# Transposing the normalised rows of groups 4 to 7 by DMA, with their normalisation half a step forward

### What does this kernel compute?

```python
def _layernorm(x, axis=-1, eps=1e-05):
    m = jnp.mean(x, axis=axis, keepdims=True)
    v = jnp.var(x, axis=axis, keepdims=True)
    return (x - m) / jnp.sqrt(v + eps)
...
        x_tran = jnp.matmul(x, W) + b
        weights = jnp.einsum('bsd,btd->bst', x_tran, x)
        lw = _loc_weights(steps)
        weights = jnp.exp(jnp.tanh(weights * lw))
        off_diag = 1.0 - jnp.eye(steps, dtype=weights.dtype)
        weights = weights * off_diag
        weights = weights / (jnp.sum(weights, axis=-1, keepdims=True) + EPS)
        return jnp.matmul(weights, x)
...
    x = x + _layernorm(_L0_attn_ref(_layernorm(x, axis=-1), L0_attn_W, L0_attn_b), axis=-1)
    x = x + _layernorm(_L0_ffn_ref(_layernorm(x, axis=-1), L0_ffn_gate_w, L0_ffn_w1, L0_ffn_b1, L0_ffn_w2, L0_ffn_b2), axis=-1)
```

### Which lines change?

Groups 0 to 3 are transposed by TensorE and copied by ScalarE or VectorE as before. For groups 4 to 7 SyncE issues eight DMA transposes each (four of the high rows, four of the low) from `vmat` straight to `xnTh` and `xnTl`, and TensorE waits for their landing. From step 2 on the statistics and the normalisation of a group are taken half a step forward: step 2 normalises group 3, and takes the statistics of group 4 and normalises it; steps 3 to 5 do both for group g+2. GpSimd's power for group g+1 comes ahead of the low rows of group g. The loops over the steps are written out on ScalarE and VectorE, and on GpSimd; TensorE has steps 2 and 3 written out.

```diff
@@ -204,6 +204,7 @@
         tp_ok = sem("tp_ok")
         tp_hi = sem("tp_hi")
         tp_lo = sem("tp_lo")
+        xnT_in = [sem(f"xnT_in{u}") for u in range(2)]
         xt_ok = sem("xt_ok")
         xt_hi = sem("xt_hi")
         xt_lo = sem("xt_lo")
@@ -319,6 +320,18 @@
             load_lw(1, LWCUT[1], LWCUT[2])
             load_lw(2, 0, LWCUT[0])
 
+            def xn_transposes(g, landed):
+
+                for part, lo in enumerate((0, VLO)):
+                    sp.wait_ge((vh_ok, vl_ok)[part], g + 1)
+                    for t in range(TB):
+                        sp.dma_start_transpose(bass.AP((xnTh, xnTl)[part], g * BLK + t * P, [[NB * BLK, P], [IB, KD], [1, P]]),
+                                               vtile(TB * g + t, lo, D)).then_inc(landed, 16)
+            for g in range(4, NB):
+                if g >= 6:
+                    sp.wait_ge(xnT_in[g % 2], 32 * TB * (g // 2 - 2))
+                xn_transposes(g, xnT_in[g % 2])
+
             def h_transposes(b, landed):
 
                 for buf, rows in ((xtTh, hrow_hi), (xtTl, hrow_lo)):
@@ -394,8 +407,7 @@
                 pool.tensor_tensor(rstd[:, u, :], vtmp[:, u, :], half[:, 0:TB], ALU.pow).then_inc(rstd_ok, 1)
 
 
-            def ln_x(g, u):
-                power(g, u)
+            def low_rows(g, u):
                 pool.wait_ge(vh_ok, g + 1)
                 pool.tensor_tensor(vblock(g, VLO, D), xn_f[:, u], vblock(g, 0, D),
                                    ALU.subtract).then_inc(vl_ok, 1)
@@ -404,9 +416,14 @@
             pool.wait_ge(var_ok, 1)
             pool.tensor_tensor(rstd[:, 0, halves[1]], vtmp[:, 0, halves[1]], half[:, halves[1]], ALU.pow).then_inc(rstd_ok, 1)
             power(1, 1)
-            with pool.Fori(1, NB // 2) as m:
-                for u in range(2):
-                    ln_x(2 * m + u, u)
+            power(2, 0)
+            low_rows(2, 0)
+            for g in range(3, NB):
+                if g == 3:
+                    power(3, 1)
+                if g < NB - 1:
+                    power(g + 1, (g + 1) % 2)
+                low_rows(g, g % 2)
             pool.wait_ge(vh_ok, NB)
 
             def rebuild_xn(b):
@@ -470,12 +487,13 @@
 
             def xt_product(g):
 
-                pe.wait_ge(tp_hi, g + 1)
+                if isinstance(g, int):
+                    pe.wait_ge(tp_hi, g + 1)
                 if not isinstance(g, int) or g > 0:
                     pe.wait_ge(z_ok, 2 * g)
                 for m in range(KD):
                     for i, (wp, xp) in enumerate(((Wh, xnTh), (Wl, xnTh), (Wh, xnTl))):
-                        if m == 0 and i == 2:
+                        if isinstance(g, int) and m == 0 and i == 2:
                             pe.wait_ge(tp_lo, g + 1)
                         for k in range(KD):
                             mm = pe.matmul(sc[:, 1, m, :], wp[:, k, m * P:(m + 1) * P], tr(xp, g, k, 0, IB),
@@ -511,15 +529,20 @@
                         mm.then_inc(acc_done, 1)
                 mm.then_inc(pv_ok, 1)
 
-            def block0_step(g, first=False):
-
-                if first:
-                    pe.wait_ge(z_ok, 1)
+            def block0_step(g, u=0, m=0, first=False):
+
+                if isinstance(g, int):
+                    if first:
+                        pe.wait_ge(z_ok, 1)
+                    else:
+                        transposes(g)
+                        pv(0, 2 * g - 3, 1)
+                    pe.wait_ge(tp_hi, g + 1)
+                    pe.wait_ge(tp_lo, g + 1)
                 else:
-                    transposes(g)
+                    pe.wait_ge(z_ok, 2 * g - 1)
                     pv(0, 2 * g - 3, 1)
-                pe.wait_ge(tp_hi, g + 1)
-                pe.wait_ge(tp_lo, g + 1)
+                    pe.wait_ge(xnT_in[u], 32 * TB * (m - 1))
                 scores(0, g, 0, wait_z=False)
                 xt_product(g)
                 pv(0, 2 * g - 2, 0, start=first, fresh=first)
@@ -566,8 +589,11 @@
             scores(0, 0, 1, wait_z=False)
             transposes(1)
             block0_step(1, first=True)
-            with pe.Fori(2, NB) as g:
-                block0_step(g)
+            block0_step(2)
+            block0_step(3)
+            with pe.Fori(2, NB // 2) as m:
+                for u in range(2):
+                    block0_step(2 * m + u, u, m)
             pv(0, NP - 3, 1)
             pe.wait_ge(xt_hi, KD * NB)
             pe.wait_ge(xt_lo, KD * NB)
@@ -807,28 +833,27 @@
             ins.then_inc(xn_ok, 1)
             v_hi(1, 1)
 
-            def block0_step(g, v, first=False, last=False):
+            def block0_step(g, v, first=False):
 
                 if first:
                     softexp(0, 0, fresh=True)
                     act.wait_ge(tp_ok, 3)
                     act.activation(xnTh[:, BLK:2 * BLK], tdst(1, 0), ACT.Copy).then_inc(tp_hi, 1)
-                else:
+                elif g < 4:
                     copy_xnT(g)
                 softexp(2 * g - 1, 1, fresh=first)
                 if first:
                     xt_bias(g)
-                if not last:
+                if g <= 2:
                     v_hi(g + 1, v)
                 if not first:
                     xt_bias(g)
                 softexp(2 * g, 0)
+                if 2 <= g < NB - 2:
+                    v_hi(g + 2, g % 2)
             block0_step(1, 0, first=True)
-            with act.Fori(1, NB // 2 - 1) as m:
-                for u in range(2):
-                    block0_step(2 * m + u, 1 - u)
-            block0_step(NB - 2, 1)
-            block0_step(NB - 1, 0, last=True)
+            for g in range(2, NB):
+                block0_step(g, (g + 1) % 2)
             softexp(NP - 1, 1)
             for u in range(2):
                 softexp(NP + u, u)
@@ -1114,26 +1139,29 @@
             x_stats(2, 0)
             split(0, 0, fresh=True)
 
-            def block0_step(g, v, left=2):
-
-                if left >= 1:
-                    x_norm(g + 1, v)
+            def block0_step(g):
+
+                if g <= 2:
+                    x_norm(g + 1, (g + 1) % 2)
+                elif g < NB - 2:
+                    x_stats(g + 2, g % 2)
                 weigh(0, 2 * g, 0)
-                split(2 * g - 1, 1, fresh=(isinstance(g, int) and g == 1))
+                split(2 * g - 1, 1, fresh=(g == 1))
+                if g == 2:
+                    x_stats(4, 0)
                 xt_split(g)
                 weigh(0, 2 * g + 1, 1)
-                if left >= 2:
-                    x_stats(g + 2, 1 - v)
+                if g == 1:
+                    x_stats(3, 1)
+                elif g < NB - 2:
+                    x_norm(g + 2, g % 2)
                 split(2 * g, 0)
             ve.wait_ge(x_in[3], 16)
-            block0_step(1, 0)
+            block0_step(1)
             ve.wait_ge(xrest_in, 16 * (NB - 4))
             ve.wait_ge(lw_in[1], 16)
-            with ve.Fori(1, NB // 2 - 1) as m:
-                for u in range(2):
-                    block0_step(2 * m + u, 1 - u)
-            block0_step(NB - 2, 1, left=1)
-            block0_step(NB - 1, 0, left=0)
+            for g in range(2, NB):
+                block0_step(g)
             ve.wait_ge(lw_in[2], 16)
             for jp in range(2):
                 weigh(1, jp, jp)
```

### What does the profiler show before the change?

One profiled execution on the slowest core, in us unless ns is written; L12 is line 12 of the kernel. 1 busy time (PEld: TensorE's weight loads), 2 busy tenths in 40 slices (PEclk: granted clock), 3 DMA queues, 4 the chain that ended last, 5 costly groups with the idle time before them and its releaser, 6 DMA issues.

```text
span 1067.6 us, 19804 instructions
## 1 busy us (share of the span) xinstructions
PE 1049.9 (98%) x7281; PEld 704.3 (66%) x7281; DVE 743.8 (70%) x1147; ACT 416.8 (39%) x509; POOL 86.8 (8%) x82
## 2 busy tenths in 40 slices
PE   8999999999999999999999999988999999999998
PEld 5666666666666666666666666665666666666665
DVE  8999688588578579669668768778654554554546
ACT  5656443443343343343444343335322222223221
POOL 2223001001001002002002000020000000000001
PEclk9999999999999999999999999999999999999999
DMA  9000000000000000000000000006100000000001
GB/s 313 13 0 0 1 1 20 0 0 15 5 0 7 12 0 0 20 0 0 20 0 0 20 1 1 20 1 179 41 2 19 20 0 20 20 0 20 20 1 40
DMA packets 32936, 22.61 MB, mean 21 GB/s; under 512 B 19792, under 2 KB 32400, under 8 KB 32528
## 3 DMA queue, kind: packets, MB, share of 16 engines
q1 hardware_dynamic: 32016, 22.00, 7.1%
q10 hardware_dynamic: 896, 0.30, 0.1%
HBM read 13.87 MB, written 4.23 MB: 17 GB/s over the span
## 4 chain that ended last, share of the span: by engine, by line
PE 88%; DVE 6%; issue 3%; ACT 1%; DMA 1%; POOL 0%; SPq 0%; DVEq 0%; ACTq 0%
PE sc L492 28%; PE sc L675 15%; PE acc L504 9%; PE acc L506 9%; PE acc L508 9%; PE acc L693 5%; PE acc L695 5%; PE acc L696 5%; PE sc L481 2%; DVE htot L1058 1%; DVE zbuf L986 1%; DVE ph L1003 1%; DVE pl L1005 1%; PE sc L467 1%; DMA lw<-in_L_ffn_w_dram 0%
## 5 line engine op out<-in xcount | busy, mean ns | idle before, releaser
L504 PE MATMUL acc<-vmat,ph 128*128 (+1 forms) x976 | 265.9, 272 | 2.2 <-DVE pl L1005 2.2
L776 ACT ACTIVATE zbuf<-zbuf 128x1024 f32<-128x1024 f32 x128 | 135.3, 1057 | 337.3 <-DVE zbuf L986 337.2
L506 PE MATMUL acc<-vmat,ph 128*128 (+1 forms) x976 | 266.9, 273 | 0.0
L508 PE MATMUL acc<-vmat,pl 128*128 (+1 forms) x976 | 265.2, 272 | 0.0
L986 DVE TENSOR_TENSOR zbuf<-sc,lw 128x1024 f32<-128x1024 f32 x128 | 156.6, 1223 | 148.0 <-PE sc L492 146.7
L1005 DVE TENSOR_TENSOR pl<-ebuf,ph 128x1024 f16<-128x1024 f32 x124 | 170.1, 1372 | 4.3
L880 ACT ACTIVATE ebuf<-sc,b1sel 128x512 f32<-128x512 f32 x128 | 81.0, 684 | 211.6 <-PE sc L675 211.6
L492 PE MATMUL sc<-xtTh,xnTh 128*128 (+1 forms) x508 | 151.0, 379 | 1.1 <-ACT xnTh L815 1.1
L492 PE MATMUL sc<-xtTl,xnTh 128*128 (+1 forms) x508 | 151.1, 379 | 0.0
L492 PE MATMUL sc<-xtTh,xnTl 128*128 (+1 forms) x508 | 151.1, 379 | 0.0
L675 PE MATMUL sc<-xtTh,vmat 128*128 (+1 forms) x512 | 141.5, 379 | 1.4 <-ACT vmat L869 1.4
(11 more groups left out here) (204 smaller groups left out, 1051.2 us busy)
## 6 DMA issues: line engine op xcount, KB each, us to landing
lw<-in_L_ffn_w_dram SPq DMA_DIRECT2D x16, 256.0 KB, 6.3
xres<-in_L_attn_x_dram SPq DMA_DIRECT2D x7, 512.0 KB, 7.1
out_dram<-xres SPq DMA_DIRECT2D x7, 512.0 KB, 2.9
lw<-lflat SPq DMA_DIRECT2D x1, 1792.0 KB, 14.3
lw<-lflat SPq DMA_DIRECT2D x1, 1232.0 KB, 10.0
xn_f<-in_L_ffn_b_dram SPq DMA_DIRECT2D x1, 1024.0 KB, 4.7
lw<-lflat SPq DMA_DIRECT2D x1, 1008.0 KB, 4.9
xtTh<-xn_f SPq DMA_TRANSPOSE x32, 2.4
```

The costliest lines, as they stand in the source:

```text
L504: pe.matmul(acc[:, t, 0:D + 1], ph[:, u, s * IB + t * P:s * IB + (t + 1) * P], vtile(jt, 0, D + 1), start=(start and s == 0), stop=False)
L506: pe.matmul(acc[:, t, 0:D], ph[:, u, s * IB + t * P:s * IB + (t + 1) * P], vtile(jt, VLO, D), start=False, stop=False)
L508: mm = pe.matmul(acc[:, t, 0:D + 1], pl[:, u, s * IB + t * P:s * IB + (t + 1) * P], vtile(jt, 0, D + 1), start=False, stop=(stop and s == 1))
L776: act.activation(zbuf[:, u], zbuf[:, u], ACT.Tanh).then_inc(tanh_ok, 1)
```

### What were the times without the change?

| what | value |
|---|---|
| median of 3 runs | 1069.69 us (1069.42 to 1069.85) |
| profiled execution: its own time, its span | 1069.51 us, 1067.6 us |
| busy: TensorE, VectorE, ScalarE, GpSimd | 98%, 70%, 39%, 8% of the span |
| all waits of TensorE before 140 us | 2.2, 1.1 and 0.5 us (L533, L492, L481), none of them in steps 2 to 7 |
| transposes of TensorE, 16 matmuls of L467 a step | from 31.1 us in step 2; at 45.09, 59.04, 72.99 and 86.94 us in steps 3 to 6; the last at 101.7 us |
| statistics of a group on VectorE | 1.39 + 0.38 + 0.17 us (L938, L942, L947) |
| normalisation of a group on VectorE | 1.38 us (L965) |
| weighing, splitting on VectorE | 1.22 us (L986); 0.69 and 1.23 us (L1003, L1005) |
| copy of a group's transposes on ScalarE | 1.02 us high, 1.02 us low (L760, L762) |
| cast of high rows on ScalarE | 1.06 us (L755) |
| DMA transpose, issue to landing | 2.4 us (L326) |

### What was predicted before the run?

TensorE was taken to bound the kernel where the change acts; 1069.7 - 4.2 + 5.4 + 1.7 = 1072.6 us, put at 1072.4 us for possibly milder collisions, 8 times in 10 between 1069.6 and 1074.6 us.

### Faster or slower?

New time over old: 1.0024, so close to no change.

| | before | changed |
|---|---|---|
| median | 1069.71 us (15 runs) | 1072.8 us (15 runs) |
| lowest to highest | 1068.82 to 1071.01 us | 1070.73 to 1073.86 us |
| profiled execution: its own time, its span | 1069.51 us, 1067.6 us | 1071.06 us, 1069.3 us |
| matmuls of TensorE | 7281 | 7217 |
| end of block 0: first copy of `acc` on ScalarE | 128.83 us | 130.95 us |

The ratio of changed to before is 1.0024, with a 95% interval of 1.0016 to 1.0032. The change made the kernel slower by 3.1 us. In the profiled executions block 0 ends 2.1 us later and all that follows takes 0.4 us less (938.8 us before, 938.4 us after), so the loss that the traces show lies in block 0. It is only half of the 3.1 us: the two profiled executions differ by 1.55 us (1069.51 and 1071.06 us). The other half is taken up again with the last two experiments.

What follows compares the result with a forecast made beforehand.

Steps and rivals of the forecast that it cites:

- TensorE bounds block 0: From the second step on TensorE runs without a wait, one step taking 13.95 us between groups of transposes.
- the transposes are work on the path: Taking the transposes of groups 4 to 7 off TensorE, about 1.05 us per sixteen, saves up to 4.2 us.
- Step 3 has a long wait: In step 3 TensorE's scores begin near 54.0 us instead of 48.62, 5.4 us lost.
- the collision: In step 3 GpSimd's low rows collide with VectorE's subtraction of the transposed product; the fifth weighing ends near 49.4 us.
- The late DMA transposes: In steps 5 and 6 the DMA transposes land about 1.2 and 0.5 us late for TensorE.
- The sum: Whole kernel: 1069.7 - 4.2 + 5.4 + 1.7 = 1072.6 us, set to 1072.4 as the collisions may be milder.
- The strongest way to a faster kernel: Step 3 loses only about 2 us and DMA transposes are never late: 1067.4 us; faster by over 0.2%: chance 0.13.

Runs made afterwards that it cites:

- the last two experiments: Changed kernel with 40 unread transposes filling TensorE's second wait of step 3, 1071.27 us; and the changed kernel measured again beside it, 1072.34 us.

### Why was the prediction right?

The main cause of the slowdown (1069.71 to 1072.8 us) is program order in step 3. ScalarE casts group 4 before it copies group 3's transposes, and GpSimd takes the power for group 4 before it makes the low rows of group 3. So TensorE's scores of step 3, which need these copies, began at 53.36 us instead of 48.62: 4.74 us lost against 3.56 us saved. With only the cast put behind the copies they began at 50.32 us, and the kernel took 1069.65 us, level with the 1069.41 us of the kernel before on that chip. With only the low rows put ahead of the power it stayed at 1071.99 us, 1.45 us of which its trace has in a fall of TensorE's clock behind the one long wait that was left. With both put right the scores began at 48.56 us, and the kernel took 1067.45 us. Program order accounts for what the traces show, 1.55 us between the profiled executions; the cause of the other 1.5 us between the medians stays open.

- **TensorE bounds block 0, and the transposes are work on the path: right, but the size was off.** The prediction took 1.05 us for the sixteen transposes of a step, which is about the busy time of their row (1.06 us) and holds the end of the last one, with which the next matmul overlaps. The weighted sum begins 0.89 us after the first transpose, and with the transposes gone a step went from 13.96 to 13.07 us. Four steps save 3.56 us, not 4.2.
- **Step 3 has a long wait: right, with its path.** The prediction followed the chain from the statistics of group 4 over the power, the low rows of group 3, the collision of these with the subtraction of the transposed product, and the late cast to the copies. Each link is in the trace: the power at 44.09 us, the low rows at 45.18 to 47.32 us, the subtraction stretched from 0.69 to 2.43 us, the normalisation at 48.93 us, the cast at 50.33 us. The forecast was 5.4 us and the trace has 4.74: the low rows began right behind the power, and VectorE was free some 0.4 us sooner than was reckoned.
- **The late DMA transposes: right in kind, too large.** Forecast were 1.2 us in step 5 and 0.5 us in step 6; the trace has 0.71 us in step 5 and none in step 6. One reason is that the power took 1.01 us there, and 1.4 us was used; the rest was not followed up.
- **The sum.** Forecast: -4.2 + 5.4 + 1.7 = 2.9 us. Block 0 of the trace: -3.56 + 4.74 + 0.71 and some 0.2 us in small pieces = 2.1 us, which is how much later it ended. That the median was only 0.4 us above the predicted 1072.4 us is partly luck. The sum of the terms was too large by 0.8 us, the rest of the kernel took 0.4 us less, and the median holds 1.5 us that was not forecast: the changed kernel's median lies 1.74 us above its profiled execution (1071.06 us), that of the kernel before 0.20 us (1069.51 us).
- **Those 1.5 us** were looked for in TensorE's clock. With 2.2 us of TensorE's idle time in step 3 filled by transposes whose results nothing reads, no time lay above 1072.1 us, where 3 of 8 of the changed kernel beside it lay above 1072.7, and the median was 1.1 us lower. This speaks for a fall of the clock in some executions after the wait. Two other kernels showed such a fall behind idle times of 3.5 us and more: the one with only the low rows put ahead of the power, and one with the DMA transposes but nothing taken forward. But in the changed kernel itself no trace caught it, and the two kernels with the cast behind the copies had three high times without a wait over 1.75 us in the traces of steps 2 to 7. The cause stays open.
- **The strongest way to a faster kernel**, that the subtraction escapes the collision and ScalarE gets group 4 early, did not happen: the subtraction took 2.43 us, and ScalarE got group 4 at 50.33 us. Only with both engines' orders put right did the kernel become faster, by 2.0 us.
- The Trainium skill, in "GPSIMD Engine Reference", section 1 "Specifications", says that GpSimd's SBUF interface is shared with VectorE and contended by VectorE instructions with two SBUF inputs. The trace agrees: the subtraction with two SBUF inputs (0.69 us) took 2.43 us while the low rows (2.14 us) ran.

### What carries over to other kernels?

When work is moved forward, look at what now stands behind it in the program order of each engine that takes part, and not only at the engine that was relieved: here one cast ahead of two copies and one power ahead of a group's low rows cost 4.74 us together, more than the 3.56 us that the transposes of four groups gave. An engine's reported wait names the last releaser only; GpSimd's low rows seemed to cost 1.7 us, and to put them first alone brought nothing (1071.99 us), as the wait for ScalarE took it over and grew from 2.72 to 4.55 us. A transfer that replaces work of the busiest engine has to be reckoned from its last input to its last landing, the issuing of all its pieces included: eight DMA transposes took 12 to 13 us from the first issue to the last landing, nearly a whole step.

### What did the runs show of the hardware?

- **A wait of TensorE can cost more than its length.** After idle times of 4.55, 3.96 and 3.50 us its granted clock stood at 0.50 for several us, and pairs of matmuls of 512 columns took 1.06 us instead of 0.59. The twelve matmuls of the scores took 4.0 to 4.3 us instead of 2.6 in all three cases. The fall need not come while the engine is idle: behind the 3.96 us TensorE had resumed at 65.85 us, and the clock was still 1.00 until 66.5 us. After 2.72, 1.75 and 1.67 us of idle time the traces show it at 1.00. The Trainium skill, in "TensorE: Matmul & The Clock Gate", Part 1, says of the start of a kernel that the point at which the clock changes depends on a phase that differs between runs of one kernel. If it is so for a fall in the middle as well, it would fit the spread of the changed kernel's times; no trace here shows that.
- **SyncE issued a DMA transpose of 128 x 256 float16 every 1.26 to 1.28 us** in most groups of four (5.03 to 5.13 us), eight in 10.2 us where nothing held them up; each landed 2.4 us after its issue (the median). Some groups of four took 5.7 to 6.3 us to issue (5.68 us at 56.50 us, with both orders put right; 6.34 us at 57.67 us, with only the cast put behind the copies), and no row tells why.
- **GpSimd's power of 128 x 4 elements took 1.01 us in some places and 1.35 to 1.41 us in others**. The short ones stand in stretches where VectorE was weighing or idle; the cause was not tested.
